# Softplus of the mixer: the subtraction of its remainder is done by GpSimd on the positive part, and VectorE only adds the logarithm

**Trace summary.** How to read it: one execution, slowest core, us unless ns; L and a number is a source line. 1 busy time by engine, 2 the same in 40 slices (tenths; PEclk the granted TensorE clock), 3 DMA queues, 4 the chain that set the end, 5 groups by cost and what they waited for, 6 DMA issues and landing times. The chain is left out here.

```text
span 4457.9 us, 58961 instructions
## 1 busy us (share of the span) xinstructions
PE 3620.6 (81%) x17806; PEld 2202.0 (49%) x17806; DVE 2921.4 (66%) x3620; ACT 1968.1 (44%) x3772; POOL 2562.8 (57%) x2035
## 2 busy tenths in 40 slices
PE   4788787777888787775799948999999994598990
PEld 2344443333444443332778834666666664465660
DVE  1989899899989999897566655666566645200112
ACT  4666666566665666562145422333333343211120
POOL 4777777777777777774277724343444423721226
PEclk7999999899999999899599969999999995699995
DMA  2000000000000000000311130000000012444556
GB/s 69 15 23 23 20 16 18 23 14 23 23 23 23 20 11 23 10 3 26 91 36 43 44 103 10 25 24 24 27 24 24 24 31 88 151 147 128 145 147 151
DMA packets 167114, 210.85 MB, mean 47 GB/s; under 512 B 15472, under 2 KB 151344, under 8 KB 166640
## 3 DMA queue, kind: packets, MB, share of 16 engines
q1 hardware_dynamic: 153424, 171.00, 12.7%
q0 software_dynamic: 12288, 33.57, 3.2%
q10 hardware_dynamic: 1184, 3.58, 0.2%
HBM read 137.52 MB, written 70.58 MB: 47 GB/s over the span
## 5 line engine op out<-in xcount | busy, mean ns | idle before, releaser
L340 POOL TENSOR_TENSOR m_dbu<-m_du,m_bs 128x904 f32<-128x904 f32 x512 | 1083.1, 2126 | 284.0 <-DVE m_hs L552 278.6
L552 DVE TENSOR_TENSOR_SCAN m_hs<-m_da,m_dbu 128x904 f32<-128x904 f32 x512 | 1041.8, 2035 | 80.8 <-ACT m_da L484 65.1
L674 PE MATMUL m_py<-m_hs,idf 128*128 128x452 f32 x2048 | 947.8, 588 | 1.2 <-DVE m_hs L565 1.2
L484 ACT ACTIVATE m_da<-m_delta,m_nega 128x448 f32<-128x448 f32 x1024 | 605.1, 627 | 213.9 <-DVE m_hs L552 203.0
L565 DVE TENSOR_TENSOR m_hs<-m_hs,m_pc 128x904 f32<-128x904 f32 x512 | 560.9, 1095 | 62.9 <-PE m_pc L665 48.0
L674 PEld LDWEIGHTS m_py<-m_hs,idf 128*128 128x128 f32 x2048 | 422.6, 207 | 260.1 <-issue 238.3
L1470 POOL TENSOR_TENSOR ga_pr<-ga_pr,ga_rec 113x1808 f32<-113x1808 f32 x64 | 205.4, 3209 | 567.5 <-DVE ga_rec L1545 567.5
L665 PE MATMUL m_pc<-m_bc,m_sel 96*128 96x452 bf16 x512 | 195.6, 382 | 268.8 <-DVE m_hs L565 268.7
L2123 DVE COPY ex_ans<-ex_pd 128x512 f32<-128x512 f32 x32 | 22.1, 692 | 464.5 <-PE ex_pd L2176 464.5
L1541 DVE TENSOR_REDUCE ga_tot<-ga_pr 113x16 f32<-113x1808 f32 x64 | 130.3, 2036 | 295.1 <-ACT ga_pr L1486 295.1
L1493 ACT ACTIVATE ga_prt<-ga_ptr 113x452 f32<-113x452 f32 x256 | 140.1, 547 | 337.3 <-PE ga_ptr L1623 333.2
(11 more groups left out here) (267 smaller groups left out, 6727.7 us busy)
## 6 DMA issues: line engine op xcount, KB each, us to landing
e_wi<-in_ewi SPq DMA_DIRECT2D x16, 1024.0 KB, 5.1
e_wo<-in_ewo SPq DMA_DIRECT2D x16, 1024.0 KB, 7.7
m_patches<-in_patches SPq DMA_DIRECT2D x16, 768.0 KB, 5.9
places<-ga_zero SPq DMA_DIRECT2D x64, 128.0 KB, 1.7
ex_tok<-places SPq DMA_DIRECT2D x16, 512.0 KB, 8.8
answers<-ex_ans SPq DMA_DIRECT2D x16, 512.0 KB, 9.6
h<-m_fresh SPq DMA_DIRECT2D x16, 448.0 KB
m_h<-h SPq DMA_DIRECT2D x16, 448.0 KB
```

The costliest lines, as they stand in the source:

```text
L340: pool.tensor_tensor(dbu[i % 4][:], du[b][:, 2 * jp:2 * jp + 2].rearrange("p j s t -> p j (s t)"), bs[:, n, :].unsqueeze(1).to_broadcast([ ...
L484: ins = act.activation(da[i % 2][:, j * C:(j + 1) * C].rearrange("p (s t) -> p s t", s=QUAD)[:, :, 1:T], delta[b][:, 2 * jp + j, :, 1:T], ...
L552: dve.tensor_tensor_scan(cell[:].rearrange("p j c -> p (j c)"), da[i % 2][:, 0:2 * C], dbu[i % 4][:].rearrange("p j c -> p (j c)"), 0.0, A ...
L674: ins = pe.matmul(py[:, j, 0:C], idf[:, :], hs[i % 4][:, j, :], start=(n == 0), stop=(n == NS - 1))
```

**Starting point.**

| what | value |
|---|---|
| time, median of 3 (lowest, highest) | 4448.4 us (4441.99, 4450.51) |
| profiled execution, its own time | 4459.62 us |
| its span | 4457.9 us |
| busy over the span: PE, DVE, ACT, POOL | 81%, 66%, 44%, 57% |
| busy from 450 to 569 us (119 us): PE, DVE, ACT, POOL | 95.75, 107.40, 72.92, 90.94 us |
| busy from 569 to 590 us (21 us): PE, DVE, ACT, POOL | 13.50, 17.18, 17.37, 15.00 us |
| mean granted TensorE clock, whole span | 0.902 |

**Computes.**

```python
gate = sigmoid(x @ W2 + b2)
u = sigmoid(_causal_depthwise_conv(x @ W1 + b1, conv_w, conv_b))
xp = u @ x_proj_w
delta = softplus(xp[..., :64] @ dt_proj_w + dt_proj_b)          # (.., 512)
dA, dBu = exp(delta[..., None] * A), delta[..., None] * Bm * u[..., None]
h = dA_t * h + dBu_t          # over time, for each of 16 states
y = sum over states of h * C_t, + u * D_skip
out = (y * gate) @ Wo + bo
```

**Change tried.** GpSimd takes the remainder off relu(z) in `delta` as soon as it has made it; VectorE no longer takes it off the logarithm and only adds the logarithm to `delta`. The counts of two semaphores follow.

```diff
@@ GpSimd, pre_b
                 if i in (28, 30):
                     r = slice(i - 28, i - 26)
-                    pool.wait_ge(d_sp, q * 4 + (i - 28) + 2)
+                    pool.wait_ge(d_sp, q * 2 + (i - 28) // 2 + 1)
...
                     pool.wait_ge(a_sp, q * 8 + 4 * r + 4)
                     pool.tensor_tensor(absz[:, part], upad[:, part, :, TAPS - 1:], absz[:, part], ALU.subtract).then_inc(g_sp, 1)
+                    pool.wait_ge(g_sp, q * 4 + 2 * r + 1)
+                    pool.tensor_tensor(delta[b][:, part], delta[b][:, part], absz[:, part], ALU.subtract).then_inc(g_sp, 1)
@@ ScalarE, pre_b and decays
-                        act.wait_ge(d_sp, q * 4)
+                        act.wait_ge(d_sp, q * 2)
...
-                    act.wait_ge(d_sp, q * 4 + (2 * jp + 2))
+                    act.wait_ge(d_sp, q * 2 + (jp + 1))
@@ VectorE, pre_b
                 if i in (27, 29):
...
-                    at = q * 4 + 2 * r
                     dve.wait_ge(a_sp, q * 8 + 4 * r + 3)
-                    dve.wait_ge(g_sp, q * 2 + r + 1)
-                    dve.tensor_tensor(lnw[:, part], lnw[:, part], absz[:, part], ALU.subtract).then_inc(d_sp, 1)
-                    dve.wait_ge(d_sp, at + 1)
+                    dve.wait_ge(g_sp, q * 4 + 2 * r + 2)
                     dve.tensor_tensor(delta[b][:, part], delta[b][:, part], lnw[:, part], ALU.add).then_inc(d_sp, 1)
```

**Effect.** Run time stayed within half a per cent, down by 0.31%.

| what | before | after |
|---|---|---|
| median (lowest, highest), 22 runs of each | 4448.34 us (4438.35, 4456.48) | 4435.35 us (4416.2, 4446.3) |
| ratio, 95% interval | | 0.9969, [0.9959, 0.998] |
| profiled execution: time, span | 4459.62, 4457.9 us | 4434.62, 4432.9 us |
| mean granted TensorE clock in it | 0.902 | 0.902 |

The kernel became faster by 13 us, 0.3%. The two profiled executions differ by 25 us; that of the kernel before lies above all 22 runs of its median, so the medians, and not this pair, give the size.

What follows compares the result with a forecast made beforehand. VectorE was taken to bound the mixer. Savings of 1.9 to 3.8 us a quad over 15 quads gave 28 to 57 us; the lower end, 29 us, gave 4419 us, range 4398 to 4438.

Steps and rivals of the forecast that it cites:

- The two local terms: Softplus's two pairs of blocks: first saves about 1.0 us a quad, second 0.9 to 2.8 us, lower end likelier.
- one slow row: VectorE's second-pair addition, 2.88 us instead of 1.10 beside two GpSimd products: the engines seem to exclude each other.
- GpSimd's added work: GpSimd's subtraction, about 2.1 us, 67 us over 32; mostly absorbed, for the first pair done before VectorE asks.
- The strongest way to the other side: Units 28 to 31: GpSimd late, VectorE waits some 3 us a quad more than saved; about 4475 us; slower 0.07.
- the 119 us read as a quad: Mixer: VectorE busy 107.40 and GpSimd 90.94 of 119 us in a quad, the ground for VectorE as bound.
- What leaves VectorE is therefore worth its full length: Mixer: VectorE bounds, so the removed subtraction of 1.09 us per quad and pair of blocks counts in full.
- waits for ScalarE: Waits for ScalarE's decays may lose some of the saving, so the lower end, 29 us, was taken.

**Why the prediction was wrong in its size.**

The prediction was 4419 us, 29 us faster; the kernel became 13 us faster (4448.34 to 4435.35 us, ratio 0.9969 [0.9959, 0.998]), inside the range and less than half of the amount.

In what follows, the mixer goes through 16 quads of 4 samples. The scan of a quad has 32 units, 0 to 31, and the softplus of the next quad ends in units 27 and 29, one pair of channel blocks in each; 15 quads have a next one. Lengths of units are read from the starts of VectorE's scans, in one trace of each kernel.

**What caused the gain.** VectorE bounds the mixer where softplus ends, and one subtraction of 1.09 us per pair of channel blocks left it. The part of a quad from unit 27 to the next quad's first took 344.8 us in sum after and 368.6 us before (368.8 us in a second trace), 23.8 us less; all else in the two profiled executions is level in sum. Lengthening VectorE's work there by 2.2 us a quad (the first pair's subtraction done three times) made the kernel 33 us slower, as 15 such quads would.

**The two local terms were about right.** The prediction gave the first pair 1.0 us a quad and the second 0.9; measured are 0.87 and 0.87, 26 us over 15 quads where it had 29; unit 28 took 2.4 us of them back, which leaves the 24. It said that VectorE's second addition would arrive together with GpSimd's next product and would more likely wait it out. It did: 590.73 against 590.67 us, and 2.99 us for an addition of 1.10 us. That the two engines exclude each other, which the prediction read from one slow row, was shown by putting GpSimd's `du` ahead of that product in the changed kernel: the second pair's addition took 1.10 us in all quads and the kernel 4395.35 us. The Trainium skill (SBUF — State Buffer, Who interferes with whom) states that a VectorE instruction with both inputs in SBUF contends with a GpSimd instruction that reads SBUF, and that the order of issue decides who waits; the traces agree, and also in that the scan, whose one input is in PSUM, kept 2.03 us beside any product.

**GpSimd's added work was absorbed, but not for nothing.** It cost 7 us from unit 27 to the next quad's first, because a product now lies under VectorE's first addition (1.31 to 1.41 instead of 1.10 us in all but the last stretch) and the second meets its product earlier: without GpSimd's subtraction this part took 337.7 instead of 344.8 us, and with it put alone into the kernel before 375.6 instead of 368.6 us. The prediction had priced it at nothing for the first pair. The strongest way to the other side, VectorE waiting for GpSimd's late work, hardly took place: VectorE waited 8.7 us in all for the new subtraction, 6.3 of it once, before the first quad. The 4475 us given for that way do not follow from its own 3 us a quad more than it saves, which over 15 quads would be 45 us, 4493 us. And the 119 us read as a quad are less than one: the quads of the kernel before take 120.0 to 127.9 us. VectorE is busy 90% of that stretch and of the mixer from 100 to 2020 us alike (1737.38 of 1920 us), so nothing in the sum hangs on it.

**The step that failed** is the first: "What leaves VectorE is therefore worth its full length". Of 24 us that the place of the change gained, 13 arrived in the medians, and the prediction had set that loss to zero, naming only waits for ScalarE. It is not particular to GpSimd's work: with VectorE's subtraction taken out and nothing added anywhere, the place gained 31 us and the kernel 18 us (4432.97 against 4450.8 us). Nor is it a fixed share: changing only GpSimd's order gained 27 us there and 22 us in all, both changes together 51.5 and 55 us, and the 32 us put in by the three subtractions cost 33 us.

The traces show one place where a gain can go. In units 2 to 4 TensorE also makes the rows of B and the output of the quad before, and has no slack left at the lower of its two clock levels: four matmuls took 3.22 instead of 1.68 us at a granted clock of 0.50, and the three units up to 12.00 instead of 9.24 us. Where nothing was added, they took 149.5 us in sum instead of 133.4 us, which by its size covers the 13 us that did not arrive. In the changed kernel six of 14 quads have 4.9 to 6.3 us of that level there, and the sum is 144.4 us; in the first trace of the kernel before, such stretches fall on other units (8.1 us a quad on units 27 to 31, 4.4 us on units 20 to 26, and never over 1.1 us on units 2 to 4), in its second trace one quad has 4.6 us. With both changes the sum is 132.3 us.

**What stays open** is whether this is where the changed kernel lost its 11 us. In the profiled pair other units gave the same 11 us back (unit 0 gave 5.0, units 20 and 23 together 5.5), so that pair differs by 25 us and the medians by 13, and the runs near the median of the kernel before have no trace. Two things speak against units 2 to 4 as the whole account: with the subtraction done three times they grew by 9 us, to 142.3 us, and nothing beyond the 33 us was lost; and the layers behind the mixer, the same in every kernel, took anything from 2361.8 to 2372.3 us in the eight traces, so a difference of 10 us can lie there as well. Nor are 14 of the 21 us explained that GpSimd's subtraction costs when it is added alone: its trace has 7 us at the place itself, another 7 us from unit 0 to unit 27, of which the cause was not sought, and not the rest. What moves the stretches of the lower clock from one unit to another was not tested.

**What to carry to other kernels.**

Work taken from the busiest engine is worth about its length at its own place, but not always in the kernel's time: 18 of 31 us arrived in one case, 13 of 24 in another, 22 of 27 in a third. Look for units in which another engine, here TensorE at its lower clock, is nearly as long as the one that bounds, and let the range hold such a loss. Where VectorE and GpSimd both read two tiles of SBUF, order the queue so that the engine that is not the bound waits: moving one GpSimd instruction ahead of a product it did not need to follow was worth about 40 us on top of this change, 28 of them at the place itself. Two changes of 13 and 22 us gave 55 us together, so neither can be judged by its own time alone.

**What the runs showed of the hardware.**

- An addition of 1.10 us that comes 0.06 us behind a GpSimd instruction takes 2.99 us: it waits the instruction out, then runs ahead of GpSimd's next one, which is delayed in turn (two products in 5.00 us instead of 4.17). The profile counts both waits as busy time.
- The time of one kernel follows the granted clock from run to run: of the 22 runs of the changed kernel the fastest took 4416.2 us at 0.907, the slowest 4446.3 us at 0.899, about 3.7 us per 0.001. Between kernels it goes the same way: 0.913 to 0.915 with both changes (4395.35 us), 0.893 to 0.897 with the subtraction done three times (4483.81 us). Which of the two drives the other was not tested.
- What a stretch at 1.2 GHz costs depends on where it falls: 6.3 us of it cost 2.8 us in units 2 to 4 of one quad (12.00 instead of 9.24 us), while in the kernel before unit 27 took 7.6 to 7.7 us in the ten quads in which 3.4 us at that level fell in it, and the same in the four in which 6.8 us did.
